# A four-layer model on one core: 40 of 72 expert tiles moved into five state-space batches

**Profiler page.** One profiled execution on the slowest core, in us unless ns is written; L12 is line 12 of the kernel. 1 busy time (PEld: TensorE's weight loads), 2 busy tenths in 40 slices (PEclk: granted clock), 3 DMA queues, 4 the chain that ended last, 5 costly groups with the idle time before them and its releaser, 6 DMA issues. The chain is left out here.

```text
span 2507.7 us, 28893 instructions
## 1 busy us (share of the span) xinstructions
PE 2002.2 (80%) x8480; PEld 1092.0 (44%) x8481; DVE 1324.7 (53%) x2577; ACT 851.8 (34%) x1629; POOL 703.6 (28%) x677
## 2 busy tenths in 40 slices
PE   2787887888887599999946667767767629999998
PEld 1344544444444366666622223323333215666665
DVE  4555465455543122222217999999999941222222
ACT  1143433443433122222224544545534212222222
POOL 0001011011111344444412244253344132444443
PEclk9698998998998799999977888878888859999999
DMA  4704304404400642222230000000000027222221
GB/s 141 127 1 102 76 27 103 85 18 102 90 23 26 211 96 45 44 46 46 38 84 0 9 20 7 26 26 1 26 26 12 14 85 213 46 47 46 43 45 27
DMA packets 92966, 141.17 MB, mean 56 GB/s; under 512 B 14512, under 2 KB 72688, under 8 KB 89712
## 3 DMA queue, kind: packets, MB, share of 16 engines
q1 hardware_dynamic: 59088, 86.35, 13.9%
q0 software_dynamic: 33792, 53.73, 10.6%
HBM read 81.25 MB, written 60.47 MB: 57 GB/s over the span
## 5 line engine op out<-in xcount | busy, mean ns | idle before, releaser
L1772 PE MATMUL ma_yp<-ma_hC,cf 128*128 128x512 f32 x512 | 313.4, 744 | 155.0 <-DVE ma_hC L1659 153.6
L1225 DVE TENSOR_TENSOR f_hid<-f_gate,f_up_p 128x512 f32<-128x512 f32 x144 | 99.0, 688 | 538.4 <-PE f_up_p L1275 538.4
L1649 DVE TENSOR_TENSOR_SCAN ma_hs<-ma_dA,ma_dBx 128x1024 f32<-128x1024 f32 x128 | 306.7, 2396 | 16.9 <-ACT ma_dA L1585 16.9
L450 DVE TENSOR_REDUCE rowmax<-mx 128x1 f32<-128x384 f32 (+3 forms) x352 | 211.6, 638 | 156.3 <-PE mx L597 153.0
L1270 PE MATMUL f_gate_p<-f_w,f_exT 128*128 x576 | 274.7, 600 | 2.0 <-ACT f_exT L1189 1.3
L1293 PE MATMUL f_out_p<-f_w,f_hT 128*128 x1152 | 272.9, 380 | 2.4 <-ACT f_hT L1197 1.5
L1275 PE MATMUL f_up_p<-f_w,f_exT 128*128 x576 | 271.5, 594 | 0.0
L378 ACT ACTIVATE probs<-sc 128x384 f32<-128x384 f32 (+1 forms) x384 | 184.1, 528 | 247.7 <-PE sc L628 245.8
L1772 PEld LDWEIGHTS ma_yp<-ma_hC,cf 128*128 128x128 f32 x512 | 105.3, 224 | 300.5 <-DVE ma_hC L1659 211.3
L1293 PEld LDWEIGHTS f_out_p<-f_w,f_hT 128*128 128x128 f32 x1152 | 207.8, 190 | 26.5 <-issue 4.3
L595 PE MATMUL mx<-KS,QS 96*128 96x384 bf16 (+3 forms) x512 | 147.6, 336 | 69.2 <-DVE rowmax L450 61.7
(11 more groups left out here) (204 smaller groups left out, 2853.7 us busy)
## 6 DMA issues: line engine op xcount, KB each, us to landing
f_w<-in_w_dram SPq DMA_DIRECT2D x48, 512.0 KB, 4.9
f_xin<-expert_rows POOLq DMA_DIRECT2D x144, 132.5 KB, 2.4
qk_parts<-parts SPq DMA_DIRECT2D x8, 1536.0 KB, 6.1
QS<-qk_parts SPq DMA_DIRECT2D x16, 384.0 KB, 8.5
KS<-qk_parts SPq DMA_DIRECT2D x16, 384.0 KB, 10.2
QS<-qk_parts SPq DMA_DIRECT2D x16, 256.0 KB, 10.8
KS<-qk_parts SPq DMA_DIRECT2D x16, 256.0 KB, 11.7
after_ffn<-x SPq DMA_DIRECT2D x8, 512.0 KB, 16.4
```

The lines of the kernel that those rows point to most:

```text
L450: nc.vector.tensor_reduce(rowmax[:, i, h:h + n], mx[u % 2][:, 0:n * (i + 1) * P].rearrange("p (h k) -> p h k", h=n), AX.X, ALU.max).then_i ...
L1649: nc.vector.tensor_tensor_scan(hs[n % 2][:, :, :].rearrange(flat), dA[n % AHEAD][:, :, :].rearrange(flat), dBx[n % 2][:, :, :].rearrange(f ...
L1772: last = nc.tensor.matmul(yp[:, c, :], ident, hC[n % 2][:, c, :], start=n == 0, stop=n == NS - 1)
```

**Timings so far.**

| What | Before |
|---|---|
| profiled execution, its own time | 2509.9 us |
| its span in the trace | 2507.7 us |
| TensorE busy | 2002.2 us (80%) |
| VectorE busy | 1324.7 us (53%) |
| ScalarE busy | 851.8 us (34%) |
| GpSimd busy | 703.6 us (28%) |
| 1400 to 1800 us, state-space batches: VectorE busy | 384.29 of 400 us |
| 1400 to 1800 us: TensorE busy, mean granted clock | 295.89 of 400 us, 0.85 |
| mean DMA rate over the span | 56 GB/s |

**Task.**

```python
x = x + attention(layernorm(x))           # 16 heads of 16, causal
x = x + experts(layernorm(x))             # 8 experts, the best 2 for each token, 256 -> 512 -> 256
x = x + state_space(layernorm(x))         # 16 states a channel, scanned over 512 steps
x = x + experts(layernorm(x))

# experts:      silu(x @ w1[e]) * (x @ w3[e]) @ w2[e], summed over the two chosen e by their weights
# state_space:  xc = silu(conv4(x) + b); dt = softplus(xc @ Wd.T @ W2.T + b2); h = exp(dt*A)*h + dt*B*xc
#               y = sum over states of h*C, + D*xc
```

**Patch.** The first expert stage works off 32 tiles (`EARLY`). The other 40 (`LATE`) run inside the first five state-space batches, eight a batch, one tile over two states. Tiles are ordered by the batch with which their tokens are complete, so that a batch can be brought back once its tiles are added. Experts' weights are fetched anew for each late tile into one of two buffers. x is held on chip for four batches in place of eight, B and C have one bank each in place of two, and the loads of the state-space weights are issued in the first expert stage.

```diff
+EARLY = 32
+LATE = MTILES - EARLY
+PER_BATCH = 8
+XR = 4
...
+            def load_tile(i):
+                if i >= 2:
+                    sp.wait_ge(t_out, i - 1)
+                e = sp.value_load(ffn.tile_expert[0:1, EARLY + i:EARLY + i + 1], min_val=0, max_val=E - 1)
+                for w, w_dram in zip(tw[i % 2], ffn.weights):
+                    sp.dma_start(w[:, :, :], w_dram[bass.ds(e, 1)].rearrange("a (c p) f -> p (a c) f", p=P)).then_inc(t_weights[i % 2], 16)
+                if i >= NX:
+                    sp.wait_ge(t_turned, i - NX + 1)
+                    sp.wait_ge(t_read, i - NX + 1)
+                row = sp.value_load(ffn.tile_row[0:1, EARLY + i:EARLY + i + 1], min_val=0, max_val=ROWS - P)
+                sp.dma_start(txin[:, i % NX, :], ffn.xs[bass.ds(row, P), :]).then_inc(t_loaded[i % NX], 16)
...
+            for i in range(LATE):
+                load_tile(i)
+                b = i // PER_BATCH
+                if b and i % PER_BATCH == 1:
+                    keep(b - 1)
+                if b and i % PER_BATCH == 3:
+                    bring_back(b + 2)
...
+            def turn_x(i):
+                pe.wait_ge(t_loaded[i % NX], 16 * (i // NX + 1))
...
+            def gate(i):
+                pe.wait_ge(t_weights[i % 2], 48 * (i // 2 + 1))
+                pe.wait_ge(t_xT, i + 1)
...
+            def lower(i):
+                pe.wait_ge(t_hT, i + 1)
+                for c in range(FC):
+                    last = nc.tensor.matmul(tile_t[:, 0:H], thT[:, c, :], tw[i % 2][2][:, c, :], start=c == 0, stop=c == FC - 1)
+                last.then_inc(t_out, 1)
+
+            def expert_step(g):
+
+                i = g // 2
+                if g % 2 == 0:
+                    if 1 <= i <= LATE:
+                        turn_hidden(i - 1)
+                    if i < LATE:
+                        gate(i)
+                else:
+                    if i < LATE:
+                        raise_(i)
+                    if 1 <= i <= LATE:
+                        lower(i - 1)
+                    if i + 1 < LATE:
+                        turn_x(i + 1)
+
             def states(b, par, nxt, more):
-                for n in range(NS):
+                for n in range(NS - 1):
                     if n < NS - 2:
                         spread_b(b, par, n + 2)
                     elif nxt:
-                        spread_b(b + 1, 1 - par, n + 2 - NS)
-                    if n < NS - 1:
-                        spread_c(b, par, n + 1)
-                    elif nxt:
-                        spread_c(b + 1, 1 - par, 0)
+                        spread_b(b + 1, 1 - par, 0)
+                    expert_step(NS * b + n)
                     between(n, b, par, nxt, more, {}, prepare)
-                    add_up(b, par, n)
...
+                    spread_c(b, par, n + 1)
+                    add_up(b, par, n)
```

More of the change, by code:

```diff
@@ L27 @@
 from contextlib import ExitStack
+from dataclasses import dataclass
 import concourse.bass as bass
@@ L60 @@
 LB = 4
+DONE_AT = (2, 3, 4, 5, 6, 7)
+NL = len(DONE_AT)
+CELLS = NL * E
+EARLY = 32
+LATE = MTILES - EARLY
+PER_BATCH = 8
+XR = 4
 ROW_ID, ROW_W = H, H + 1
@@ L540, in _ @@
             way.weigh(dve, B - 1, (B - 1) % 2)
-            way.finish_dve(dve)
+            way.finish_dve_by_level(dve)
         @block.tensor
@@ L824, in begin @@
         self.tick = sb("tick", [P, 2])
+        if by_level:
+            self.levels = sb("levels", [P, NL, E])
+            self.tiles_to = sb("tiles_to", [P, 1 + NL, E])
+            self.cell = {name: sb(f"cell_{name}", [P, NL, E]) for name in ("count", "ends", "starts", "off", "open", "own")}
+            self.found = {name: sb(f"found_{name}", [P, 1]) for name in ("off", "expert", "none", "row", "shift")}
+            self.wide = self.tcmp[:, 0:2 * MTILES // E, :].rearrange("p a b -> p (a b)").rearrange("p (k t) -> p k t", k=2)
         self.stat_done = sem("stat_done")
@@ L1006, in inv_std, with widen_tables @@
+    def widen_tables(self, pe):
+        pe.wait_ge(self.cells_ready, 2)
+        self.nc.tensor.matmul(self.logit_bank[:, 288:288 + 2 * MTILES], self.ones,
+                              self.wide.rearrange("p k t -> p (k t)"), start=True, stop=True).then_inc(self.tables_wide, 1)
     def inv_std(self, act, r):
@@ L1026, in ratios, with turn @@
         self.nc.scalar.activation(self.ratio[:, :], self.gap[:, :], ACT.Exp).then_inc(self.ratio_ready, 1)
-    def turn(self, pe, r, par):
+    def turn(self, pe, r, par, cs=range(HC)):
         pe.wait_ge(self.xh_ready, r + 1)
-        for c in range(HC):
+        for c in cs:
+            if c and self.turn_banks[0] is self.turn_banks[1]:
+                pe.wait_ge(self.xT_ready, HC * r + c)
             for i in range(QT):
@@ L1174, in _ @@
                 turn_over(n, n, 0, 0 if n else None)
-            with pool.Fori(1, MTILES // LB - 1) as it:
+            with pool.Fori(1, n_tiles // LB - 1) as it:
                 for n in range(LB):
@@ L1199, in _ @@
             copy_x(0, 0)
-            with act.Fori(0, MTILES // 2 - 1) as it:
+            with act.Fori(0, n_tiles // 2 - 1) as it:
                 for par in range(2):
                     tile(2 * it + par, par)
-            tile(MTILES - 2, 0)
-            tile(MTILES - 1, 1, more=False)
+            tile(n_tiles - 2, 0)
+            tile(n_tiles - 1, 1, more=False)
         @block.vector
@@ L1308, in _ @@
             round_(0)
-            with pe.Fori(1, MTILES // LB - 1) as it:
+            with pe.Fori(1, n_tiles // LB - 1) as it:
                 round_(it)
-            for t in range(MTILES - LB, MTILES):
+            for t in range(n_tiles - LB, n_tiles):
                 turn_h(t, t % 2)
-                if t + 1 < MTILES:
+                if t + 1 < n_tiles:
                     gate_up(t + 1, (t + 1) % 2)
-                if t + 2 < MTILES:
+                if t + 2 < n_tiles:
                     turn_x(t + 2, t % 2, (t + 2) % LB, (t + 2) // LB)
@@ L1317, in _, with __init__, sb, load @@
                 down(t, t % 2)
-def build_mamba(nc, sems, x, cf, cb_in, d, eps, x_kept, back, way2, x_out, kept):
+@dataclass
+class LateExperts:
+    weights: list
+    xs: object
+    total: object
+    tile_expert: object
+    tile_row: object
+    is_expert: object
+class MambaWeights:
+    def __init__(self, nc, sems, ctx, d, cb_in):
+        def sb(name, shape, dt=F32):
+            return ctx.enter_context(nc.sbuf_tensor(f"ma_{name}", shape, dt))
+        self.convw = sb("convw", [P, HC, TAPS])
+        self.convb = sb("convb", [P, HC])
+        self.wdt = sb("wdt", [P, HC, RANK])
+        self.wdt2 = sb("wdt2", [RANK, H])
+        self.dtb = sb("dtb", [P, HC])
+        self.wbc = sb("wbc", [P, HC, SPLITS * BCR])
+        self.spread = sb("spread", [SPLITS * BCR, BCR * P], BF16)
+        self.A = sb("A", [P, HC, NS])
+        self.D = sb("D", [P, HC])
+        self.w_in = sems.enter_context(nc.semaphore("ma_w_in"))
+        self.d, self.cb_in = d, cb_in
+    def load(self, sp):
+        d, w_in = self.d, self.w_in
+        by_half = "(c p) n -> p c n"
+        sp.dma_start(self.convw[:, :, :], d["conv_w"].rearrange(by_half, p=P)).then_inc(w_in, 16)
+        sp.dma_start(self.convb[:, :], d["conv_b"]).then_inc(w_in, 16)
+        sp.dma_start(self.wdt[:, :, :], d["x_proj_dt_w"].rearrange(by_half, p=P)).then_inc(w_in, 16)
+        sp.dma_start(self.wdt2[:, :], d["dt_proj_w"]).then_inc(w_in, 16)
+        sp.dma_start(self.dtb[:, :], d["dt_proj_b"]).then_inc(w_in, 16)
+        sp.dma_start(self.wbc[:, :, :], d["BC_proj_w"].rearrange(by_half, p=P)).then_inc(w_in, 16)
+        sp.dma_start(self.A[:, :, :], d["A_log"].rearrange(by_half, p=P)).then_inc(w_in, 16)
+        sp.dma_start(self.D[:, :], d["D_param"]).then_inc(w_in, 16)
+        sp.dma_start(self.spread[:, :], self.cb_in[0:SPLITS * BCR, CB_SEL:CB_N]).then_inc(w_in, 16)
@@ L1325, in build_mamba @@
+def build_mamba(nc, sems, cf, weights, eps, x_kept, back, way2, x_out, kept, ffn):
     ident = cf[:, CF_ID:CF_ID + P]
@@ L1371, in build_mamba, with at, prep_bank @@
         yT = sb("yT", [P, HC, S])
-        bB = [ps(f"bB{i}", [P, 512]) for i in range(2)]
-        bC = [ps(f"bC{i}", [P, 512]) for i in range(2)]
+        x = sb("x", [P, XR * QT, H])
+        bB = ps("bB", [P, 512])
+        bC = ps("bC", [P, 512])
         yp = ps("yp", [P, HC, 512])
-        pp = [ps(f"pp{i}", [P, 512]) for i in range(2)]
-        w_in = sem("w_in")
+        pp = ps("pp", [P, 512])
+        tile_g = ps("tile_g", [P, 512])
+        tile_u = ps("tile_u", [P, 512])
+        tile_t = ps("tile_t", [P, 512])
+        NX, NY = 3, 4
+        tw = [[sb(f"tw{k}_{i}", [P, HC, F] if k < 2 else [P, FC, H]) for k in range(3)] for i in range(2)]
+        txin = sb("txin", [P, NX, HX])
+        txT = sb("txT", [P, HC, P])
+        tgate = sb("tgate", [P, F])
+        thid = sb("thid", [P, F])
+        thT = sb("thT", [P, FC, P])
+        tyo = sb("tyo", [P, NY, H])
+        trow_id = sb("trow_id", [P, NY], I32)
```

(181 more changed lines are left out.)

359 lines of the change are left out of this document (235 added, 124 removed).

**Effect.** New time over old: 1.1483, so slower.

The changed kernel takes 2878.03 us, the median of four runs (2873.89 to 2883.18), against 2506.83 us before. The ratio is 1.1483, with a 95% interval of 1.1461 to 1.1505.

The account below looks back on a forecast made before the run. TensorE was taken to bound the first expert stage, VectorE the state-space batches. From 2507 us, 232 off for tiles, 352 more for batches, 20 for the clock, 10 off for loads make 2637 us; predicted 2635 us, range 2510 to 2720.

Parts of the forecast that it names:

- Tiles that leave the first expert stage: First expert stage: forty tiles fewer at 5.8 us each take 232 us off, all of it on the path.
- earlier loads of the state-space weights: State-space weights loaded earlier, in the first expert stage: give back perhaps 10 us.
- The stop for the fetch: State-space batches with tiles: TensorE stands still for the whole fetch of weights and rows, once a tile, 7.5 us.
- TensorE's own work: State-space batches with tiles: two states and a tile make 12.2 us of TensorE work where two states took 10.9 us.
- The clock: Batches with tiles: with TensorE standing still, the clock (0.85 mean) will not rise, taken as 20 us more.
- Other waits: Batches with tiles: the prediction's sum has no term for waits other than the fetch.
- The sum: Whole kernel: 2507 - 232 + 352 + 20 - 10 = 2637 us, with 352 us lost in five batches.
- The way to the other side: Batches with tiles: rows overtake weights, work overlaps to 11 us, batch 120 us, kernel about 2430 us; faster: chance 0.10.

**Why the prediction was right in kind and wrong in size.**

The main cause of the slower time is the fetch of a late tile. It waits for the projection of the tile two before, and TensorE's very next instruction needs the rows that are requested behind it. TensorE stood still 8.7 us a tile. With the rows requested first and a third weight buffer, the kernel took 2463.0 us in place of 2878.0 us: 415 us of loss, more than the 371 us by which the change is slower. The forecast named this wait and its side rightly, with 2635 us and a range up to 2720 us. The time was 2878 us. Two terms of its sum failed: the slower clock behind each stop, taken as 20 us for five batches (4 us a batch), was worth 21 us a batch; and the waits other than the fetch, put at nothing without a reason, took 19 us a batch. Point by point:

- **Tiles that leave the first expert stage: nearly right.** The forecast took 232 us off, and 10 us more for earlier loads of the state-space weights. The first step of the state-space loop starts 231 us earlier, at 1099.85 in place of 1331.1 us. Of this, 224 us lie before the stage's last down projection starts (1040.2 in place of 1264.6 us) and 7 us between it and the loop; that the earlier loads made these 7 us is not shown.
- **The stop for the fetch: right in kind, a little small.** The forecast was 7.5 us a tile; 269.6 / 31 = 8.7 us was measured, 67 us a batch in place of 60. Its pieces were 1.1 us for an address load and issue and 7.3 us for the weights, which make 8.4 us; it gave no reason for taking 7.5. The 7.3 us was the step from one round of weight requests to the next, and a request for late weights landed after 4.6 us in the median, so that the size came near is in part luck. In one tile (1399.7 us) the weights were requested 0.75 us after the projection, the rows 2.2 us later, and TensorE went on 5.0 us after that. The rows do queue behind the weights, as the forecast had assumed: they landed 5.7 us after their issue in the median, while a row load at 1099.51 us of the kernel with three buffers, issued by the same engine with no weights under way, took 2.1 us. The Trainium skill ("DMA: Bandwidth & Descriptors", section "Issuing engines are not separate DMA queues") says that DMAs of all issuing engines run on the same 16 DMA engines and interleave. The trace of the kernel before agrees: row loads issued by GpSimd landed after 3.9 us in the median while weights issued by SyncE were under way (832 to 895 us), and after 2.4 us later in that stage (900 to 1200 us). Late rows issued by another engine than the weights were not run.
- **TensorE's own work: a little small.** The forecast was 12.2 us for two states and a tile, 98 us a batch. Without stops TensorE was busy 104 us a batch, at a clock of 0.91 to 0.94.
- **The clock: mis-sized, 20 us for all five batches.** The forecast took the clock of the old batches (0.85) as a floor that would merely not rise. It fell to 0.76 to 0.78 in the batches with tiles. In the tile at 1399.7 us the stop was followed by work at 0.50, with 3.62 us for a sum and 1.88 us for the next one. TensorE was busy 125.1 us a batch with the stops and 104.3 us without: 20.8 us a batch in place of 4. The Trainium skill ("TensorE: Matmul & The Clock Gate", section "HAM oscillation — how this bites in real kernels") advises arranging a loop so that TensorE does not wait for DMAs in its midst and keeps its clock; the traces agree, with a mean clock of 0.77 with the stops and 0.91 to 0.94 without. The cost went with the number of stops more than with their length: with the rows requested first alone, 24 stops of 5.0 us in four batches cost 487.1 - 417.3 = 70 us of busy time, against 83 us for 31 stops of 8.7 us, so 2.7 to 2.9 us a stop.
- **Other waits: left out.** TensorE idled about 19 us more a batch (847 - 500.3 - 269.6 = 77.1 us in four). 49.3 us of it was waiting for ScalarE's output of a tile: 29 us right behind the start of a batch, where ScalarE waits for shares that GpSimd works out behind a scatter, and 20 us ahead of the end of one, where ScalarE first waits for VectorE's routing. The forecast had nothing for either. With the shares two tiles ahead and nothing else changed, the kernel took 2829.3 us, and 19.1 us of the 49.3 us were left.
- **The sum.** 67 + 104 + 21 + 19 = 211 us a batch, against 847 / 4 = 212 us measured; the forecast's terms make 60 + 98 + 4 = 162 us. The first of the five batches lost less than the others (104 us, against 123 us each), so the five lost 596 us in all, where the forecast had 352 + 20 = 372 us. These 224 us, the 11 us that were not won ahead of the loop (231 in place of 242) and 5 us in the last three batches make 240 of the 241 us by which its sum, 2637 us, was missed.
- **The way to the other side: its condition did not come.** It supposed that the rows would overtake the weights and land 4 us after the projection, for about 2430 us. In the tile at 1399.7 us TensorE went on 8.0 us after it. Rows requested a tile earlier did not bring that time either: the kernel still took 2680.1 us, since the weights then held the gate projection 5.0 us in 24 of 32 tiles. It fell below the kernel before only with the third buffer. The forecast had said that the weights would land with the rows, and did not follow it to the wait behind.

What stays open is what the third buffer would do without the earlier request for the rows, and what the wait behind VectorE's routing costs the kernel, since no run moved it.

**What to carry to other kernels.**

When work is put into another engine's list, look at what releases each fetch and at what stands next in the list behind that release. Two buffers hide nothing if the refill starts when the old contents were last read and the next instruction needs the new ones; the small request moved ahead and one more buffer turned a loss of 15% into a gain of 1.8%. Count a stop of TensorE twice: once as time, and once as the slower clock after it. Here the stops took 270 us in four batches and the clock behind them 83 us, and shortening them without removing them saved only 13 of these 83 us.

**What was not expected of the hardware.**

The weight of the clock was the surprise. A stop of 8 us was followed by about 4 us at a granted clock of 0.50, in which the sum of a state took 3.62 us in place of 1.88 us. Over four batches the same work kept TensorE busy 500 us in the changed kernel and 417 us with the rows requested first and three weight buffers. Stops of 5.0 us in place of 8.7 us, with the rows requested first and two buffers, still left it at 487 us. Fetching 1.5 MB of weights a tile, with 130 GB/s over all DMAs, slowed VectorE little: its busy time in four batches with three buffers was 366 us, against 362 us in the changed kernel at 78 GB/s. The weights themselves landed a little later, 5.2 us after their issue in the median in place of 4.6 us.
